# Reordering VectorE and ScalarE work in the gradient sweep, and the product z1 taken in split f32r form

### Which function is being tuned?

```python
p = reduce_window(x, -inf, max, window=(1, 2, 1), strides=(1, 1, 1), padding='SAME')
h = conv(p, blur_kernel, strides=(2,), padding='SAME')        # 8 x 1500 x 256
x = layernorm(h)
keys, values = x @ Wk, x @ Wv
alr = sigmoid(x @ Wlr + blr) * 0.1
def loss_fn(params):                    # _lmm: twice x = x + silu(x @ Ws[i] + bs[i])
    preds = _lmm(*params, keys).reshape(-1, 256)
    per_tok = mean((preds - values.reshape(-1, 256)) ** 2, axis=-1)
    return sum(per_tok * alr.reshape(-1))
gWs, gbs = grad(loss_fn)((Ws, bs))
nWs, nbs = adamw_step(Ws, gWs), adamw_step(bs, gbs)
h = h + _lmm(nWs, nbs, x @ Wq)
h = h + sum_e w[:, e] * expert_e(layernorm(h))                 # 8 experts of three layers
```

### What does the change do?

The gradient sweep's pipeline gets one more lag: pooling, blur and the moments of the norm each run one pair further ahead. The norm's shift, minus mean times rstd, moves from one VectorE operation (L702) to three small ScalarE ones, and the normed tokens are written at the start of ScalarE's step. On VectorE the pooling moves up ahead of x1, the two sums of dz become one pass of 125 x 1024 on a joint buffer, and it stands ahead of the low part of `x_t`. For z1, ScalarE now writes the high part of x1's transpose and VectorE the low part, and z1 is the sum of three f32r products per k instead of one f32 product; the weights' parts are made once in the setup.

```diff
+        dz = sb("dz", [TOK, 2, 2, 2, D])
         dz1_t = sb("dz1_t", [128, 2 * KT, TP])
         back = sb("back", [TOK, 2, D])
-        dz0 = sb("dz0", [TOK, 2, 2, D])
         dz_sum = sb("dz_sum", [TOK, 2, 2, D])
         g0_raw = sb("g0_raw", [128, KT, D])
...
         weight_parts = [(w[:, HI, :, lo:hi], w[:, LO, :, lo:hi], src, 1.0) for w, lo, hi, src in (
             (w_kz, 0, D, raw_k[:, :, :]), (w_v, 0, D, raw_v[:, :, :]),
             (w_q, 0, D, raw_q[:, :, :]), (w_v, D, D + 2, raw_lr[:, :, :]))]
+        weight_parts.append((w_z1[:, HI], w_z1[:, LO], raw_w[:, 1], 1.0))
         weight_parts.append((bias_h[:, :, :], bias_l[:, :, :], raw_b[:, :, :], 1.0))
         weight_parts.append((w_kz[:, HI, :, D:2 * D], w_kz[:, LO, :, D:2 * D],
                              p_zd[:, :].rearrange("p (k n) -> p k n", k=KT), 1.0))
...
-            for t in (-3, -2, -1):
+            for t in (-4, -3, -2, -1):
                 step(Duo(0, t))
...
                 def step(s):
-                    if s.has(-1):
-                        po.wait_ge(mv_ready, s.n(-1))
-                        po.tensor_tensor(var_eps[:, :, :], mv[:, :, 1:2],
+                    if s.has(-2):
+                        po.wait_ge(mv_ready, s.n(-2))
+                        po.tensor_tensor(var_eps[:, :, :], mv[:, s.slot(-2, 2), :, 1:2],
                                          ln_eps[0:TOK, :].unsqueeze(1).broadcast_to([TOK, 2, 1]),
                                          ALU.add).then_inc(eps_added, 1)
-                        po.wait_ge(eps_added, s.n(-1))
-                        if s.has(1):
-                            po.wait_ge(xn_ready, s.n(1))
...
                             last = nc.scalar.activation(scaled_diff[:, k, v, :], diff[:, v, :], ACT.Copy,
                                                         scale=rate[:, k, v, :])
                         last.then_inc(scaled_ready, 1)
+                    if s.has(-1):
+                        k, d = s.slot(-1, 2), s.at(-1)
+                        act.wait_ge(rstd_ready, s.n(-1))
+                        if s.has(0):
+                            act.wait_ge(shift_ready, s.n(0))
+                        nc.scalar.activation(minus_mean[:, :, :], mv[:, k, :, 0:1], ACT.Copy,
+                                             scale=-1.0).then_inc(mean_ready, 1)
+                        act.wait_ge(mean_ready, s.n(-1))
+                        if s.has(0):
+                            act.wait_ge(xn_ready, s.n(0))
+                        for v in range(2):
+                            last = nc.scalar.activation(shift[:, v, :], minus_mean[:, v, :], ACT.Copy,
+                                                        scale=rstd[:, k, v, :])
+                        last.then_inc(shift_ready, 1)
+                        act.wait_ge(shift_ready, s.n(-1))
+                        if s.has(2):
+                            act.wait_ge(g0_added, s.n(2))
+                        for v in range(2):
+                            last = nc.scalar.activation(xn[:, s.slot(-1, 3), v, :], hbuf[:, 2 * d + v, :],
+                                                        ACT.Identity, scale=rstd[:, k, v, :],
+                                                        bias=shift[:, v, :])
+                        last.then_inc(xn_ready, 1)
                     if s.has(0):
                         act.wait_ge(kz_filled, s.n(0))
                         if s.has(1):
                             act.wait_ge(m0_ready, s.n(1))
                         nc.scalar.activation(t0[:, :, :], kz[:, 1], ACT.Tanh, scale=0.5).then_inc(t0_ready, 1)
-                        nc.scalar.activation(s0[:, :, :], kz[:, 1], ACT.Silu).then_inc(s0_ready, 1)
-                    if s.has(0):
-                        act.wait_ge(s0_ready, s.n(0))
-                        nc.scalar.activation(c0[:, :, :], s0[:, :, :], ACT.Copy, bias=-1.0).then_inc(c0_ready, 1)
                     if s.has(1):
                         act.wait_ge(dz1t_filled, s.n(1))
                         if s.has(2):
                             act.wait_ge(dx_filled, s.n(2))
                         nc.scalar.copy(dz1_t[:, :, 0:TOK], four(p_tr)[:, :, 0:TOK]).then_inc(dz1t_ready, 1)
                     if s.has(0):
+                        if s.has(1):
+                            act.wait_ge(x1_ready, s.n(1))
+                        nc.scalar.activation(s0[:, :, :], kz[:, 1], ACT.Silu).then_inc(s0_ready, 1)
                         act.wait_ge(v_filled, s.n(0))
                         if s.has(1):
                             act.wait_ge(rate_ready, s.n(1))
                         nc.scalar.activation(rate_raw[:, :, :], v_out[:, :, D:D + 1], ACT.Tanh,
                                              bias=half_rate[:, :], scale=0.5).then_inc(raw_rate_ready, 1)
-                    if s.has(-1):
-                        k, d = s.slot(-1, 2), s.at(-1)
-                        act.wait_ge(shift_ready, s.n(-1))
-                        if s.has(2):
-                            act.wait_ge(g0_added, s.n(2))
-                        for v in range(2):
-                            last = nc.scalar.activation(xn[:, s.slot(-1, 3), v, :], hbuf[:, 2 * d + v, :],
-                                                        ACT.Identity, scale=rstd[:, k, v, :],
-                                                        bias=shift[:, k, v, :])
-                        last.then_inc(xn_ready, 1)
-                    if s.has(0):
+                        act.wait_ge(s0_ready, s.n(0))
+                        nc.scalar.activation(c0[:, :, :], s0[:, :, :], ACT.Copy, bias=-1.0).then_inc(c0_ready, 1)
                         act.wait_ge(raw_rate_ready, s.n(0))
                         if s.has(2):
                             act.wait_ge(scaled_ready, s.n(2))
                         nc.scalar.activation(rate[:, s.slot(0, 2)], rate_raw[:, :, :], ACT.Copy,
                                              bias=1.0).then_inc(rate_ready, 1)
-                    if s.has(0):
                         act.wait_ge(x1t_filled, s.n(0))
                         if s.has(1):
                             act.wait_ge(z1_filled, s.n(1))
-                        nc.scalar.copy(x1_t[:, :, 0:TOK], four(p_tr)[:, :, 0:TOK]).then_inc(x1t_ready, 1)
...
                             dve.wait_ge(scaled_ready, s.n(2))
                         nc.vector.tensor_tensor(diff[:, :, :], u[:, :, :], s1[:, :, :],
                                                 ALU.add).then_inc(diff_ready, 1)
+                    if s.has(-2):
+                        d = s.at(-2)
+                        dve.wait_ge(tok_ops, s.n(-2) * TOK_OPS)
+                        for v in range(2):
+                            last = nc.vector.bn_stats(stats[:, v, :], hbuf[:, 2 * d + v, :])
+                        last.then_inc(stats_ready, 1)
+                    if s.has(1):
                         dve.wait_ge(t1_ready, s.n(1))
                         dve.wait_ge(c1_ready, s.n(1))
                         if s.has(2):
                             dve.wait_ge(dz1_ready, s.n(2))
+                        if s.has(-2):
+                            dve.wait_ge(stats_ready, s.n(-2))
+                            if s.has(0):
+                                dve.wait_ge(xn_ready, s.n(0))
                         nc.vector.scalar_tensor_tensor(out=m1[:, :, :], in0=t1[:, :, :], scalar=1.0, in1=c1[:, :, :],
                                                        op0=ALU.subtract, op1=ALU.mult).then_inc(m1_ready, 1)
-                    if s.has(-1):
-                        d = s.at(-1)
-                        dve.wait_ge(tok_ops, s.n(-1) * TOK_OPS)
+                    if s.has(-2):
+                        if not s.has(1):
+                            dve.wait_ge(stats_ready, s.n(-2))
+                            if s.has(0):
+                                dve.wait_ge(xn_ready, s.n(0))
                         for v in range(2):
-                            last = nc.vector.bn_stats(stats[:, v, :], hbuf[:, 2 * d + v, :])
-                        last.then_inc(stats_ready, 1)
+                            last = nc.vector.bn_aggr(mv[:, s.slot(-2, 2), v, :], stats[:, v, :])
+                        last.then_inc(mv_ready, 1)
                     if s.has(1):
                         k = s.slot(1, 2)
                         dve.wait_ge(scaled_ready, s.n(1))
                         if s.has(3):
                             dve.wait_ge(g1_added, s.n(3))
-                        nc.vector.scalar_tensor_tensor(out=dz1[:, k], in0=m1[:, :, :], scalar=2.0,
+                            dve.wait_ge(summed, s.n(3))
+                        nc.vector.scalar_tensor_tensor(out=dz[:, k, 1], in0=m1[:, :, :], scalar=2.0,
                                                        in1=scaled_diff[:, k], op0=ALU.subtract,
                                                        op1=ALU.mult).then_inc(dz1_ready, 1)
+                    if s.has(-4):
+                        pool_rows(s)
```

(107 more changed lines are left out.)

17 lines of the change are left out of this document (9 added, 8 removed).

### Where does the old version spend its time?

One profiled execution on the slowest core, in us unless ns is written; L12 is line 12 of the kernel. 1 busy time (PEld: TensorE's weight loads), 2 busy tenths in 40 slices (PEclk: granted clock), 3 DMA queues, 4 the chain that ended last, 5 costly groups with the idle time before them and its releaser, 6 DMA issues.

```text
span 2682.7 us, 40908 instructions
## 1 busy us (share of the span) xinstructions
PE 2533.8 (94%) x14090; PEld 2188.5 (82%) x14090; DVE 1738.8 (65%) x3062; ACT 1547.7 (58%) x2513; POOL 655.2 (24%) x613
## 2 busy tenths in 40 slices
PE   3999999999956999999999999999999999999998
PEld 3777777777745888888888888888888888888887
DVE  3888888888746565656565665656556565655654
ACT  2444444454424666666666666666666666666665
POOL 4655656556424011011101111011101101110100
PEclk8999999999977999999999999999999999999999
DMA  4232232322233001010101101010100101010000
GB/s 130 78 107 87 85 95 89 102 83 74 56 104 90 32 9 62 9 47 31 47 32 31 40 16 39 31 47 31 47 24 16 58 12 47 31 47 16 13 19 9
DMA packets 115499, 135.73 MB, mean 51 GB/s; under 512 B 54327, under 2 KB 105370, under 8 KB 113362
## 3 DMA queue, kind: packets, MB, share of 16 engines
q1 hardware_dynamic: 115362, 133.68, 15.9%
HBM read 72.22 MB, written 49.15 MB: 45 GB/s over the span
## 4 chain that ended last, share of the span: by engine, by line
PE 67%; DVE 2%; ACT 1%; issue 1%; SPq 0%; POOL 0%; DMA 0%; ACTq 0%; DVEq 0%; POOLq 0%
PE p L1498 58%; PE p_r L1498 7%; DVE h2s L1330 1%; PE p_r L1562 1%; PE p_r L1572 1%; ACT h2s L1241 0%; PE p_r L1611 0%; SPq L1110 0%; ACT ffn_w L1298 0%; POOL ffn_w L1221 0%; DMA h1f<-in_L_ffn_W_dram 0%; PE p_r L1606 0%; DVE xn L1383 0%; PE p_r L1586 0%; SPq L1118 0%
## 5 line engine op out<-in xcount | busy, mean ns | idle before, releaser
L1498 PE MATMUL p<-ffn_w,h2s 128*125 128x256 f32 x4608 | 602.7, 282 | 4.3 <-DVE h2s L1330 4.2
L1498 PEld LDWEIGHTS p<-ffn_w,h2s 128*125 128x125 f32 x4608 | 582.9, 186 | 28.5 <-issue 6.1
L1498 PE MATMUL p<-xt_use,ffn_w 128*128 128x500 f32 x2304 | 558.9, 391 | 0.0
L1498 PE MATMUL p<-h1s,ffn_w 128*128 128x500 f32 x2304 | 553.0, 389 | 0.9 <-DVE h1s L1330 0.9
L1236 ACT ACTIVATE h2f<-p,bn_shift,bn_scale 128x500 f32<-128x500 f32 x384 | 295.5, 770 | 423.7 <-PE p L1498 423.6
L1330 DVE TENSOR_TENSOR h2s<-h2f,h2s 128x500 fp32r<-128x500 f32 x384 | 275.1, 719 | 363.2 <-ACT h2s L1241 363.2
L1498 PEld LDWEIGHTS p<-xt_use,ffn_w 128*128 128x128 f32 x2304 | 428.9, 188 | 87.4 <-issue 3.7
L1498 PEld LDWEIGHTS p<-h1s,ffn_w 128*128 128x128 f32 x2304 | 420.0, 188 | 75.3 <-DVE h1s L1330 1.3
L1330 DVE TENSOR_TENSOR h1s<-h1f,h1s 128x500 fp32r<-128x500 f32 x384 | 262.0, 687 | 310.1 <-ACT h1s L1241 309.3
L1323 DVE SCALAR_TENSOR_TENSOR acc<-p,gate,acc 125x256 f32<-125x256 f32 x768 | 333.1, 477 | 71.3 <-PE p L1498 65.8
L1236 ACT ACTIVATE h1f<-p,bn_shift,bn_scale 128x500 f32<-128x500 f32 x384 | 295.5, 770 | 78.6 <-PE p L1498 78.6
(11 more groups left out here) (214 smaller groups left out, 3224.6 us busy)
## 6 DMA issues: line engine op xcount, KB each, us to landing
x_dram<-x_t SPq DMA_DIRECT2D x96, 250.0 KB, 5.4
xin<-x_dram SPq DMA_DIRECT2D x23, 1000.0 KB, 5.7
h_dram<-hbuf SPq DMA_DIRECT2D x48, 250.0 KB
xt_use<-xt_new SPq DMA_DIRECT2D x12, 1000.0 KB, 9.9
out_dram<-acc SPq DMA_DIRECT2D x24, 500.0 KB
hin<-h_dram SPq DMA_DIRECT2D x46, 250.0 KB
rows<-in_x_dram SPq DMA_DIRECT2D x8, 1250.0 KB
rows<-in_x_dram SPq DMA_DIRECT2D x8, 1000.0 KB
```

The source lines that it names most:

```text
L1498: last = mm(dst, left(h, k), right(g, k), start=(n == 1), stop=(n == 3 * KT), skip_group_check=True)
```

### How long did it take before?

| what | value |
|---|---|
| time, median of 3 (lowest to highest) | 2685.83 us (2685.01 to 2685.91) |
| profiled execution, its span | 2684.71 us, 2682.7 us |
| PE, DVE, ACT, POOL busy in the whole span | 94%, 65%, 58%, 24% |
| window 100 to 420 us (gradient sweep, 320 us): PE, DVE | 298.44 us, 277.73 us |
| same window: ACT, POOL | 157.87 us, 194.24 us |
| granted TensorE clock in that window | 1.00 |
| VectorE passes of 125 x 512, two operands, other than L724 and L735 | 659 to 692 ns |
| pooling pass of 125 x 1024 on VectorE (L614) | 2287 ns |

### Did it help?

Run time went down by 2.3%.

| | before | changed |
|---|---|---|
| time, median (lowest to highest) | 2685.67 us (2685.01 to 2685.91) | 2621.32 us (2618.71 to 2630.2) |
| ratio, 95% interval | | 0.9767 (0.9744 to 0.979) |
| span of the profiled execution | 2682.7 us | 2619.8 us |
| VectorE's first u, last u (one per pair) | 54.43 us, 734.35 us | 59.60 us, 672.00 us |
| mean length of a pair between them | 14.47 us | 13.03 us |

The kernel is 64 us faster. Between the first and the last u lie 47 pairs, 1.44 us shorter each: 67.5 us won. The sweep's first pair comes 5.2 us later, and the second sweep takes what it took. The 13.03 us are a mean of two kinds of pair: some 30 of the 47 take 12.6 to 13.1 us, the others 13.4 to 13.7.

A forecast was written before the change was run, and what follows sets the result against it. TensorE's instruction stream was taken to set the pace: pairs fall from 14.57 to 13.6 us, 0.95 us less times 48, 45 us; setup adds 3 us. 2685.8 - 45 + 3 = 2643 us, range 2618 to 2672.

The forecast's parts named there:

- The prediction's sum: Whole kernel: 2685.8 us, less 45 us (0.95 us a pair, times 48), plus 3 us of setup, gives 2643 us.
- The waits for the normed tokens and for dz1 go: TensorE's weight loads: idle 1.16 us for normed tokens and 0.57 us for dz1 a pair vanish, up to 1.7 us.
- 0.7 us a pair come back, as the low part of x1 stands behind m0 and back: TensorE's transposes of the normed tokens wait some 0.7 us for `p_tr`, making a pair of 13.6 us.
- VectorE budget of 13.2 us: VectorE's 12.65 us a pair, less shift 1.2, plus x1's low part 0.67 and m0 at 1716 ns, some 660 before.
- The z1 products cost TensorE nearly nothing: TensorE's z1 block: six f32r loads with matmuls take 0.75 us, the plain product's four loads 0.73 us.
- my estimate of 12.6 us for that floor: TensorE's time for a pair without its idle waits and some 0.3 us of smaller gaps: about 12.6 us.
- The shift leaves VectorE, 1.2 us: VectorE's list: the norm's shift moves to ScalarE, taking 1.2 us a pair off VectorE.
- Setup: Before the sweep: a weight split and an early step add some 3 us.
- The way to the other side: Slowed m0 and 2.3 us dz sum: VectorE needs 14.2 us, pair 14.8 us, 2699 us; chance of slower 0.10.

### Why was the prediction right in its direction and in the waits that go, and short in its size?

I forecast 2643 us, in a range of 2618 to 2672; the kernel took 2621.32 us, near the range's lower end. I had 45 us won in the pairs and 3 us lost in the setup; the traces show 67.5 us and 5.2 us.

**The main cause.** The gain comes from the reordering: the norm now runs a pair ahead, and VectorE's list from x1 to the low part of `x_t` is free of the shift and of the pooling. The changed kernel with z1 back in one plain f32 product took 2616.81 us against 2686.19 us before, ratio 0.9743 (0.9726 to 0.9759), so the reordering alone gives all of it. Before, a pair closed through two paths: one through the late normed tokens on TensorE, one through VectorE's list. With the pooling alone moved ahead of x1 the kernel took 2687.83 us, no change, though VectorE's path then had 2.0 us of slack; so the normed tokens' path bound by itself. That VectorE's path was as long rests on one reading, the low part of `x_t` ready 0.04 us ahead of the product that needs it; no run has the norm alone a pair ahead. In the changed kernel, with the pooling alone put back the time was 2656.88 us: 29 us faster than before, and 36 us slower than the changed kernel, with TensorE now waiting for the low part of `x_t` in 41 of some 42 pairs. The pooling's new place is worth nothing while the norm is late and 36 us once it is early. The prediction's sum had no term for this: it followed TensorE's waits and VectorE's busy time, and not the path through VectorE's list. That the change shortens this path together with the other was luck for the forecast.

**"The waits for the normed tokens and for dz1 go": right.** The weight loads' wait for ScalarE's normed tokens fell from 42.2 us to none in the stretch of 100 to 680 us, that for dz1 from 23.3 to 0.9 us. The reason given for dz1, that its sum no longer stands ahead of diff, is not the only one that would do: with the pooling alone moved, that wait went as well, and 0.6 us a pair came up instead for ScalarE's copy of dz1's transposes. In the changed kernel that wait is gone too, and its ScalarE makes this copy earlier in its list; that this order had a part is likely, not shown, as no run has it alone.

**"0.7 us a pair come back, as the low part of x1 stands behind m0 and back": about right in sum, in another split.** The waits for `p_tr` are 15.3 us over some 44.5 pairs, 0.34 us each, half of what I said, and another 0.27 us go to the low part of `x_t`, which stood in no term of the sum: 0.61 us together. The VectorE budget of 13.2 us behind it was wrong. VectorE's busy time is 290.67 us of 320, 11.8 us for a pair of 13.03. I had left the pooling at its 2287 ns, and it takes 1217 ns at its new place, before the blur starts; m0 takes 1347 ns, not 1716; and dz0 fell from 1763 to 1039 ns. Against that stand two rises I had left out of the sum: the joint sum of dz takes 2195 ns for 1179 and 681 apart, and diff, now beside the blur in part of the pairs, 1015 ns for 679.

**"The z1 products cost TensorE nearly nothing": the loads were nearly right, the block was not.** This is the term that was mis-sized most: of the 0.49 us a pair by which the forecast fell short (1.44 measured, 0.95 forecast), 0.32 are here. Twelve f32r loads and two bias loads take 1.64 us where eight plain ones and two bias loads took 1.96: each bias load follows f32r products and takes 0.12 us to the next load instead of 0.21, and each group of six 0.70 instead of 0.76. I had set that at zero. No gain of it is left in the end, since VectorE pays for it with x1's low part: the changed kernel without the split ran pairs of 12.9 us with no waits to speak of, with it pairs of 13.03 us on average. The 12.9 us are TensorE's floor with the plain product; my estimate of 12.6 us for that floor, from which smaller gaps had been taken off as well, is reached only with the split, in the shortest pairs. The split alone, put into the kernel before, made it slower: 2705.41 us, ratio 1.0072 (1.0055 to 1.0089), as the transposes of the normed tokens then waited 1.79 us for `p_tr`.

**"The shift leaves VectorE, 1.2 us": its place counted, not its engine.** With the shift back on VectorE right behind diff, the changed kernel took 2625.24 us, ratio 0.9772 against 0.9767, and the operation 148 ns. Between m0 and back it took 1222 ns and the kernel 2643.5 us.

**Setup.** Put at 3 us; the first pair's u comes 5.2 us later. The z1 weights' parts are a small share: without them it comes 0.4 us earlier. In the timeline of the start, changed kernel, the first product waits for VectorE, and VectorE for the blur:

```profile
47.41 0.75 DVE L664 BATCH_NORM_STATS2 stats<-hbuf 125x6 f32<-125x256 f32 x2 [7.12 <-POOL hbuf L458]
...
49.48 0.67 DVE L743 TENSOR_TENSOR x_t<-p_tr,x_t 128x500 fp32r<-128x500 f32 x1
50.20 2.07 PE L801 MATMUL p_kz<-w_kz,x_t 128*125 128x512 f32 x4 [5.92 <-DVE x_t L743]
```

Before, this product stood at 43.85 us, with 1.38 us of wait. The normed tokens' transposes ahead of it are only 1.8 us later than before (43.22 us against 41.40). Now the moments of the following pair and a pooling of 1.19 us stand ahead of the first low part of `x_t` in VectorE's list, and VectorE sits idle 7.12 us until that pair's blur has ended.

**The way to the other side**, a VectorE list of 14.2 us that binds, did not come: the pooling left GpSimd's stretch, and the joint sum of dz costs 0.3 us more than the two passes it replaces, which took 1.86 us, and not the 1 us more that I had put. What is left of it are the longer pairs of 13.4 to 13.7 us.

### What carries over to other kernels?

When an engine's idle time is small but regular, follow every path into the next step's first operation before pricing a move: where a second is about as long, a cure for one can be worth nothing alone and much beside the other, as the pooling's move was here (0 and 36 us). Give the latency-bound side chain (moments, rstd, shift) a step of its own in the pipeline, and put work without a deadline where the engine waits anyway, here the pooling ahead of x1. An operation's price belongs to its place in the list, so re-read each moved row by what will run beside it.

### What did the runs show of the hardware that I had not expected?

An operation of 125 x 2 elements on VectorE takes 148 ns with no GpSimd operation beside it, or 1222 ns when it starts within one of the blur's, and then it ends with it. The operations of VectorE with one operand in PSUM (back, the low parts) take 0.66 to 0.68 us in any place; those of 125 x 512 with two in SBUF take 0.66 to 1.83. "SBUF — State Buffer" in the Trainium skill, section "SBUF: two separate sides", says that GpSimd shares a port pair with VectorE operations of two SBUF inputs, held for a whole instruction by whoever starts first, while the other waits. The traces agree in that one of the two is longer by about the length of the other, and the changed kernel shows how sharp it is. Timeline of two neighbouring pairs, a long and a short one:

```profile
258.18 1.27 POOL L456 TENSOR_TENSOR hbuf<-hbuf,tap 125x512 f32<-125x512 f32 x1
258.19 1.81 DVE L735 SCALAR_TENSOR_TENSOR dz<-m,back 125x512 f32<-125x512 f32 x1
...
262.86 0.29 PEld L801 LDWEIGHTS p_kz<-w_kz,x_t 128*125 128x125 f32 x2 [0.83 <-DVE x_t L743]
```

```profile
271.56 1.83 POOL L456 TENSOR_TENSOR hbuf<-hbuf,tap 125x512 f32<-125x512 f32 x1
271.57 0.68 DVE L735 SCALAR_TENSOR_TENSOR dz<-m,back 125x512 f32<-125x512 f32 x1
```

Both start within 0.01 us of each other, and either may win; the recorded starts, GpSimd's 0.01 us ahead in both pairs, do not tell which. Where GpSimd wins, its operation takes 1.27 us and dz0 1.81, and TensorE waits 0.83 us for the low part of `x_t`; where VectorE wins, dz0 takes 0.68 us, GpSimd's operation 1.83, and TensorE waits for nothing there. In all 16 long pairs of the sweep dz0 takes 1.80 to 1.82 us and TensorE waits 0.83 to 0.87 us; in the short ones dz0 takes 0.67 or 0.68. This is how one program has pairs of two lengths.
